# Audio tower kernel: the projected tokens stay in frame order, frame by frame in the last convolution groups, with the first normalisation folded into the projection

**Trace summary.** One profiled execution on the slowest core, in us unless ns is written; L12 is line 12 of the kernel. 1 busy time (PEld: TensorE's weight loads), 2 busy tenths in 40 slices (PEclk: granted clock), 3 DMA queues, 4 the chain that ended last, 5 costly groups with the idle time before them and its releaser, 6 DMA issues.

```text
span 556.5 us, 11594 instructions
## 1 busy us (share of the span) xinstructions
PE 529.2 (95%) x4105; PEld 499.1 (90%) x4105; DVE 319.4 (57%) x708; ACT 281.1 (51%) x429; POOL 281.9 (51%) x343
## 2 busy tenths in 40 slices
PE   5888999999999999999999998988999999999997
PEld 3778999999999999999999998887588889999997
DVE  4568667676767676757544557526389756221212
ACT  1456667676766666676744576523256444111211
POOL 2473848484848575666343797524034500055444
PEclk9999999999999999999999999999999999999999
DMA  6200000000000000000034000012000020500001
GB/s 178 79 2 1 2 2 0 0 0 0 0 0 0 0 0 0 0 0 0 1 134 207 1 2 1 1 40 90 1 2 1 2 85 2 229 1 0 1 0 44
DMA packets 6151, 15.43 MB, mean 28 GB/s; under 512 B 1216, under 2 KB 4831, under 8 KB 5352
## 3 DMA queue, kind: packets, MB, share of 16 engines
q1 hardware_dynamic: 6120, 15.00, 7.8%
HBM read 13.79 MB, written 1.20 MB: 27 GB/s over the span
## 4 chain that ended last, share of the span: by engine, by line
PE 59%; issue 15%; POOL 14%; DVE 6%; ACT 4%; SPq 1%; POOLq 0%; DMA 0%; DVEq 0%; ACTq 0%
PE ps L607 17%; POOL rstd L1112 7%; PE ps L889 6%; PE ps L589 3%; PE ps L652 3%; POOL vare L1109 3%; PE ps L615 3%; PE ps L617 3%; PE ps L616 3%; PE ps L556 2%; PE ps L868 2%; PE ps L872 2%; PE ps L869 2%; PE ps L870 2%; PE ps L871 2%
## 5 line engine op out<-in xcount | busy, mean ns | idle before, releaser
L607 PE MATMUL ps<-shared,x 128*128 128x128 f32 (+1 forms) x792 | 125.3, 307 | 0.5 <-ACT x L941 0.5
L934 ACT ACTIVATE sq<-ps 128x512 f32<-128x512 f32 (+3 forms) x107 | 60.1, 562 | 117.4 <-PE ps L617 71.4
L607 PEld LDWEIGHTS ps<-shared,x 128*128 128x128 f32 x792 | 110.4, 191 | 6.1 <-ACT x L941 0.7
L1112 POOL TENSOR_TENSOR rstd<-vare,neg_half 128x4 f32<-128x4 f32 (+3 forms) x107 | 103.1, 963 | 9.7 <-POOL vare L1109 2.6
L1243 DVE TENSOR_REDUCE var<-sq 128x4 f32<-128x512 f32 (+3 forms) x107 | 67.9, 635 | 42.2 <-ACT sq L934 42.0
L1109 POOL TENSOR_TENSOR vare<-var,eps 128x4 f32<-128x4 f32 (+3 forms) x107 | 27.9, 261 | 126.7 <-DVE var L1243 126.7
L607 PE MATMUL ps<-shared,early 128*128 128x128 f32 x672 | 89.6, 275 | 0.9 <-ACT early L941 0.7
L607 PEld LDWEIGHTS ps<-shared,early 128*128 128x128 f32 x672 | 83.2, 192 | 1.5 <-ACT early L941 0.9
L1104 POOL TENSOR_TENSOR rstd<-vare,neg_half 128x10 f32<-128x10 f32 x40 | 78.6, 1968 | 7.6 <-DVE vare L1216 6.2
L1250 DVE TENSOR_TENSOR yn<-ps,rstd 128x512 f32<-128x512 f32 (+3 forms) x107 | 68.3, 638 | 13.2 <-POOL rstd L1112 13.1
L941 ACT ACTIVATE x<-ps,col 128x512 f32<-128x512 f32 (+3 forms) x96 | 71.4, 744 | 5.2 <-PE ps L652 5.1
(11 more groups left out here) (184 smaller groups left out, 920.7 us busy)
## 6 DMA issues: line engine op xcount, KB each, us to landing
x<-gate_table SPq DMA_DIRECT2D x1, 3072.0 KB, 10.4
shared<-in_down SPq DMA_DIRECT2D x1, 1728.0 KB, 7.0
wg_a<-in_gate SPq DMA_DIRECT2D x1, 1152.0 KB, 5.4
wg_b<-in_gate SPq DMA_DIRECT2D x1, 1152.0 KB, 8.8
wu_a<-in_up SPq DMA_DIRECT2D x1, 1152.0 KB, 11.1
wu_b<-in_up SPq DMA_DIRECT2D x1, 1152.0 KB, 13.4
shared<-in_x SPq DMA_DIRECT2D x2, 450.0 KB, 6.0
shared<-in_conv_w SPq DMA_DIRECT2D x1, 640.0 KB, 7.8
```

The costliest lines, as they stand in the source:

```text
L607: return nc.tensor.matmul(prod[g.bank][:, P * t:P * (t + wide)], src[:, P * frame:P * frame + P], cw[:, base + block:base + block + wide, ...
L934: nc.scalar.activation(sq[:, g.par, 0:g.tiles * P], prod[g.bank][:, 0:g.tiles * P], ACT.Square, scale=P ** -0.5).then_inc(sq_done, 1)
L1112: pool.tensor_tensor(rstd[:, g.par, 0:t], vare[:, g.par, 0:t], neg_half[:, 0:t], ALU.pow).then_inc(rstd_done, 1)
```

**Timings so far.**

| | before |
|---|---|
| time, median of 3 runs | 558.33 us (556.56 to 558.4) |
| the profiled execution's own time | 558.27 us |
| its span | 556.5 us |
| PE (TensorE) busy | 529.2 us, 95% |
| DVE (VectorE) busy | 319.4 us, 57% |
| POOL (GpSimd) busy | 281.9 us, 51% |
| ACT (ScalarE) busy | 281.1 us, 51% |
| mean granted TensorE clock | 1.0 of full speed |
| chain that ended last, by engine | PE 59%, issue 15%, POOL 14%, DVE 6%, ACT 4% |

**Reference program.**

```python
for w, g, b, s in zip(conv_ws, ln_gs, ln_bs, strides):        # 7 layers
    h = gelu(layernorm(conv1d(h, w, s)) * g + b)
norm_h = layernorm(h) * fln_g + fln_b                          # over 128 channels
h = norm_h @ proj_w + proj_b                                   # 128 -> 192
h = h + attention(layernorm(h))                                # 12 heads, width 16; over 192
h = h + ffn(layernorm(h))                                      # 8 experts, top 2, and a shared one
```

**Modification.** The gain of the first (final-layer) normalisation is multiplied into the projection weights on the chip, the mean over the channels is taken out of the weights by a product with a matrix of ones, and its shift goes into the bias. So each frame is projected straight from its GELU output `x6`, and the factor 1/std is applied to the projected frame. The projected frames stay in frame order (128 partitions) through the normalisation over 192, and are brought into clip order only by the copies of the turned result. Frames are handled in batches of 4, 1 and 1, the first two between the last convolution groups. The weights are prepared at groups 80 to 83. The residual `h1`, which attention adds later in clip order, is written to memory frame by frame and read back. What was done at the end for all six frames (see the removed lines) is gone; the numbers of fillers at these places change too.

```diff
+FOLD_AT = 80
...
+BATCHES = ((0, 4), (4, 5), (5, 6))
+PROJ_RSTD, LN1_RSTD = (1, 2, 5), (3, 4, 6)
+LN2_RSTD = 6
...
+        def turned_frame(f):
+            return ps[:, 5, P * f:P * f + P] if f < 4 else ps[:, f - 4, 0:P]
+        def projected(f):
+            bank, at = ((6, 0), (6, E), (3, 0), (3, E), (5, 0), (2, 0))[f]
+            return ps[:, bank, at:at + E]
+        def turned_tokens(k):
+            n = BATCHES[k][1] - BATCHES[k][0]
+            if k == 0:
+                return ps[:, 5, 0:n * P], ps[0:E - P, 6, 0:n * P]
+            a, b = ((3, 0), (1, 2))[k - 1]
+            return ps[:, a, 0:P], ps[0:E - P, b, 0:P]
...
+            for k, (first, end) in enumerate(BATCHES):
+                sp.wait_ge(h1_made, end)
+                for f in range(first, end):
+                    for h in range(2):
+                        sp.dma_start(h1_moved.rearrange("(b h j) e -> j h b e", h=2, j=NF)[f, h],
+                                     h1_frames[CLIPS * h:CLIPS * h + CLIPS, f, :]).then_inc(h1_out, 16)
+            sp.wait_ge(h1_out, 2 * NF * 16)
+            sp.dma_start(h1, h1_moved.rearrange("(a p) e -> p a e", p=TT)).then_inc(h1_in, 16)
             sp.wait_ge(act_done, GROUPS)
...
+            def turn_frames(k):
+                first, end = BATCHES[k]
+                pe.wait_ge(act_done, BATCH_GROUP[k] + 1)
+                for f in range(first, end):
+                    last = nc.tensor.transpose(turned_frame(f), x6[:, P * f:P * f + P], id_f[:, :])
+                last.then_inc(frames_turned, 1)
+            def project(k):
+                first, end = BATCHES[k]
+                pe.wait_ge(fold_ready, 2)
+                for f in range(first, end):
+                    if f == 2:
+                        pe.wait_ge(norm_done, GROUPS - 3)
+                    if f == 4:
+                        pe.wait_ge(frame_stats, 1)
+                    last = nc.tensor.matmul(projected(f), x6[:, P * f:P * f + P], proj_g[:, :], start=True, stop=True)
+                last.then_inc(frames_projected, 1)
+            def turn_tokens1(k):
+                first, end = BATCHES[k]
+                pe.wait_ge(ln1_norm, end)
+                for f in range(first, end):
+                    a, b = (t[:, P * (f - first):P * (f - first) + P] for t in turned_tokens(k))
+                    nc.tensor.transpose(a, y1[:, f, 0:P], id_f[:, :])
+                    last = nc.tensor.transpose(b, y1[:, f, P:E], id_f[:, :])
+                last.then_inc(ln1_turned, 1)
             for k, g in enumerate(TAIL):
                 while turned_to <= max(g.fed):
                     turn_group(every[turned_to - BEFORE_TAIL + 2])
                     turned_to += 1
+                if g.n == GROUPS - 2:
+                    project(0)
                 if g.n >= GROUPS - 2:
                     keep_clock(4, 7)
+                if g.n == FOLD_AT + 1:
+                    pe.wait_ge(fold_scaled, 2)
+                    nc.tensor.matmul(ps[:, 7, 0:E], ones[:, :], proj_g[:, :], start=True, stop=True)
+                    nc.tensor.matmul(ps[:, 7, 2 * P:2 * P + E], shift_cols[:, :], proj_sb[:, :],
+                                     start=True, stop=True).then_inc(fold_summed, 1)
                 multiply(g)
-                if g.n >= GROUPS - 3:
-                    keep_clock(6, 7)
+                if g.n == GROUPS - 3:
+                    turn_frames(0)
+                if g.n == GROUPS - 2:
+                    turn_group(every[turned_to - BEFORE_TAIL + 2])
+                    turned_to += 1
+                    keep_clock(8, 7)
+                    turn_frames(1)
+                    project(1)
+                    keep_clock(4, 7)
                 while turned_to <= g.n - 2:
                     turn_group(every[turned_to - BEFORE_TAIL + 2])
                     turned_to += 1
-            while turned_to < GROUPS - 1:
-                turn_group(every[turned_to - BEFORE_TAIL + 2])
-                turned_to += 1
-            def turn_frames(part):
-                pe.wait_ge(act_done, FLN_FED[part] + 1)
-                pe.wait_ge(norm_done, GROUPS - BANKS + part + 1)
-                a, b = FLN_PARTS[part]
-                for j in range(a, b):
-                    last = nc.tensor.transpose(ps[:, FLN_BANK[part], P * (j - a):P * (j - a) + P], x6[:, P * j:P * j + P], id_f[:, :])
-                last.then_inc(fln_turned, 1)
-            keep_clock(5, 7)
+            keep_clock(10, 7)
             turn_group(TAIL[-1])
-            turn_frames(0)
-            turn_frames(1)
-            keep_clock(12, 7)
-            for part, (a, b) in enumerate(FLN_PARTS):
-                pe.wait_ge(fln_norm, part + 1)
-                for j in range(a, b):
-                    last = nc.tensor.transpose(ps[:, 5 + part, P * (j - a):P * (j - a) + P],
-                                               sq[:, part, P * (j - a):P * (j - a) + P], id_f[:, :])
-                last.then_inc(fln_back, 1)
-            keep_clock(6, 7)
-            pe.wait_ge(fln_done, 2)
-            pe.wait_ge(proj_in, 32)
-            for a in range(NT):
-                o = ps[0:TT, 4 + a // 2, E * (a % 2):E * (a % 2) + E]
-                last = nc.tensor.matmul(o, nT[:, TT * a:TT * a + TT], proj_sb[:, :], start=True, stop=True)
-                if a % 2:
-                    last.then_inc(proj_done, 1)
-            def turn_tokens(which, t, bank_a, bank_b):
-                pe.wait_ge(ln_norm, NT * which + 4 * (t + 1))
+            turn_tokens1(0)
+            turn_frames(2)
+            project(2)
+            turn_tokens1(1)
+            keep_clock(18, 7)
+            turn_tokens1(2)
...
-            keep_clock(16, 3)
-            turn_tokens(0, 0, 0, 2)
-            keep_clock(3, 3)
-            pe.wait_ge(h1_ready, NT // 2)
-            pe.wait_ge(yTa_ready, 1)
-            pe.wait_ge(yTb_ready, 1)
+            pe.wait_ge(yTa_ready, len(BATCHES))
+            pe.wait_ge(yTb_ready, len(BATCHES))
             for g in range(QKV_FIRST):
-                if g == 3:
-                    turn_tokens(0, 1, 1, 3)
                 qkv(g)
...
-            ordered = nT.rearrange("p (b h j) -> p j h b", h=2, j=6)
-            for part, (a, b) in enumerate(FLN_PARTS):
-                act.wait_ge(fln_back, part + 1)
-                for j in range(a, b):
-                    last = nc.scalar.activation(ordered[:, j, :, :],
-                                                ps[:, 5 + part, P * (j - a):P * (j - a) + P].rearrange("p (h b) -> p h b", h=2),
-                                                ACT.Identity, bias=col[:, 15:16], scale=col[:, 7:8])
-                last.then_inc(fln_done, 1)
             nc.scalar.activation(table_warm[:, :], neg_half[:, 0:1], ACT.Exp)
-            def copy_tokens(which, t, bank):
+            for k in range(len(BATCHES)):
+                act.wait_ge(ln1_turned, k + 1)
+                nc.scalar.activation(by_clip(yT_a, k), by_frame(turned_tokens(k)[0]), ACT.Copy).then_inc(yTa_ready, 1)
...
+                if g.n == GROUPS - 3:
+                    rstd_frames(0)
+                if g.n == GROUPS - 2:
+                    rstd_frames(1)
+                    rstd_frames1(0)
+            rstd_frames1(1)
+            rstd_frames(2)
+            rstd_frames1(2)
+            pool.wait_ge(ln1_norm, NF)
             pool.memset(vext, 1.0).then_inc(v_ones, 1)
-            for t in range(2):
-                rstd_tokens(2 + t, ln_stats, 2 * t + 2, TT, 4 * t, 4 * t + 4)
...
+            def stats_frames(k):
+                dve.wait_ge(frames_turned, k + 1)
+                for f in frames_of(k):
+                    last = nc.vector.bn_stats(stat[:, f, :], turned_frame(f))
+                last.then_inc(frame_stats, 1)
+            def join_frames(k, stats):
+                dve.wait_ge(stats, 2 * k + 1)
+                for f in frames_of(k):
+                    last = nc.vector.bn_aggr(mv[:, f, :], stat[:, f, :])
+                last.then_inc(stats, 1)
+            def scale_frames(k, some=None):
+                dve.wait_ge(frames_projected, k + 1)
+                dve.wait_ge(tok_rstd, PROJ_RSTD[k])
+                for f in frames_of(k, some):
+                    nc.vector.scalar_tensor_tensor(h1_frames[:, f, :], projected(f), rtok[:, f:f + 1], proj_b_sb[:, :],
+                                                   ALU.mult, ALU.add).then_inc(h1_made, 1)
+            def stats_frames1(k, some=None):
+                for f in frames_of(k, some):
+                    dve.wait_ge(h1_made, f + 1)
+                    last = nc.vector.bn_stats(stat[:, f, :], h1_frames[:, f, :])
+                if f == BATCHES[k][1] - 1:
+                    last.then_inc(ln1_stats, 1)
+            def norm_frames(k, some=None):
+                dve.wait_ge(tok_rstd, LN1_RSTD[k])
+                for f in frames_of(k, some):
+                    nc.vector.tensor_scalar(y1[:, f, :], h1_frames[:, f, :], mv[:, f, 0:1], rtok[:, f:f + 1],
```

(198 more changed lines are left out.)

19 lines of the change are left out of this document (11 added, 8 removed).

**Forecast.** A relay between TensorE products and GELUs, then a lone chain behind the last GELU, was taken to bound the kernel around the change. 2.5 + 2.0 - 8.5 - 0.9 = -4.9 us gave 553.4 us, range 549.5 to 557.5.

**Effect.** Change in run time: -1.3%.

| | before | changed |
|---|---|---|
| time, median | 558.37 us (556.56 to 558.4) | 550.73 us (549.73 to 551.6) |
| ratio, 95% interval | | 0.9865 [0.9843, 0.9888] |
| the profiled execution: time / span | 558.27 / 556.5 us | 551.6 / 549.8 us |
| PE (TensorE) busy | 529.2 us | 523.4 us |
| granted TensorE clock, mean | 1.0 | 1.0 |

The kernel is faster by 1.35%. So stretches are compared from the start of group 80's product onward.

What follows compares the result with a forecast made beforehand.

Steps and rivals of the forecast that it cites:

- A relay, not a full engine, bounds the end of the tail; what is carried early is hidden there: In the last convolution groups each TensorE product waits for a GELU just before; five frames' normalisations go before the last GELU.
- Behind the last GELU 8.5 us are saved: From last GELU's end to first Q product, 15.3 us shrink to an estimated 6.8 us with one frame's chain left.
- The chain of one frame: Behind the last GELU: about 5 us of steps, estimated at 6.8 us because 18 fillers precede the last turn.
- The last GELU is pushed back by about 2 us: In the last groups, four projections (1.4 us), longer fillers and VectorE's early-frame work delay the last GELU about 2 us.
- Preparing the weights costs 2.5 us: At the weight preparation TensorE waits for VectorE after the preceding group's reduction; with scaling and two sums it loses 2.5 us.
- The claim that nothing takes such a loss up: At the weight preparation TensorE has no slack, so its 2.5 us loss counts in full.
- Token turns gone from the Q and K products, 0.9 us: The second set of token turns leaves the Q and K products: 0.7 us plus a little waiting, 0.9 us saved.
- The trip through memory hides behind attention: The rest, including the projected tokens' trip through memory, should hide behind attention; no time was charged for it.
- The strongest case against: VectorE's inserted 7.4 us and GpSimd's 2.2 us of powers fall between the last groups, giving 561 us; slower had chance 0.11.

**Why the forecast of a faster kernel held, and where its sum was off.**

The main cause of the gain: five of the six output frames are carried through both normalisations while the last convolution groups still run, instead of all six behind the last GELU. From the start of the last GELU to the first Q product it was 15.72 us and is 6.47 us. With the new, shorter chain kept and all six frames put back behind the GELU it was 12.46 us, and that kernel took 556.90 us against 558.29, ratio 0.9986 [0.9965, 1.0007]. So of the 9.25 us, 5.99 come from the overlap and 3.26 from the steps that are gone.

The forecast was 553.4 us, 4.9 us less. The profiled executions, counted from where the two kernels begin to differ (the start of group 80's product), give 6.95 us less (263.89 to 256.94), and the medians 7.6. The 6.95 us are 9.25 behind the last GELU and 0.65 at the Q and K products, less 2.25 for preparing the weights and 0.74 for the later last GELU, and 0.04 at the end. The steps of the forecast:

- *A relay, not a full engine, bounds the end of the tail; what is carried early is hidden there.* Right in direction, not for all of it. TensorE was 95% busy by the page before, but much of it near the end was fillers: one run of 32 filler instructions behind the last GELU took 3.73 us. Of the work put between the last groups, 0.74 us showed in the time.
- *Behind the last GELU 8.5 us are saved.* 9.25 us were. The chain of one frame was put at 6.8 us from the GELU's end to the first Q product and took 6.01 (375.92 to 381.93). Two errors of opposite sign lie in the 6.8 us. The chain without fillers was put at about 5 us and took 5.62 in the kernel without the 18 fillers. That those fillers stand in line before the last turn was right, but they were charged 1.8 us and cost 0.4: without them the first Q product came 0.39 us sooner.
- *The last GELU is pushed back by about 2 us.* This is the step that was most wrong. With the delay from preparing the weights taken off, it is 0.74 us. Group 104 starts undelayed, group 105 0.39 us late and group 106 0.92 us late (the products start at 362.62, 367.17 and 372.40, against 360.12, 364.28 and 368.98 before, less 2.50 us of earlier delay). The forecast added up the new work and took nothing off for what it replaced. The four projections did cost 1.30 us (364.98 to 366.28; 1.4 was forecast), but ahead of them the four turns of frames (0.60 us) replaced fillers of 1.50 us, so group 102's turn came 0.91 us sooner (363.60 less 2.50 against 362.01). That leaves the 0.39 us. The next 0.53 us come from fillers, one turn and one projection ahead of group 105's turn, which started 0.68 us after its input was ready (370.61 to 371.29) and before 0.06 us after it (367.75 to 367.81). Behind group 106, 0.18 us come back: before, fillers had held the last turn from 371.47, when its input was ready, to 371.91; now the wait is 0.07 us (375.04 to 375.11), while the input itself comes 0.15 us later behind the product. The reductions of groups 105 and 106 on VectorE start about as long after the product as before (1.51 and 0.98 us; 1.54 and 0.98 before), so its passes over the early frames ran in its idle time.
- *Preparing the weights costs 2.5 us.* 2.25 us, 1.33 of it a wait for VectorE. Its two steps ended 0.36 us behind the reduction (297.38 against 297.02), where 0.7 was forecast. The claim that nothing takes such a loss up was tested: with TensorE's two sums of the weights one group later the wait was gone, preparing the weights cost 0.66 us, and 1.66 us less passed from group 80 to the end.
- *Token turns gone from the Q and K products, 0.9 us.* 0.65 us (9.39 to 8.74).
- *The trip through memory hides behind attention.* Right by the trace: the twelve writes land 2.0 us (median) after their issue, the read back is issued at 381.08 and lands 4.9 us later, at 386.0, and the first addition that needs it starts at 415.83. The time from the first scores to the end is 159.13 us, 159.17 before.

So the forecast stood 2 us on the cautious side: 1.26 us by the push of the last GELU, where turns that took the place of fillers were charged in full, 0.75 by the chain behind it and 0.25 by the weights, less 0.25 at the Q and K products. The strongest case against, that all inserted vector and power work lands between the last groups and the kernel takes 561 us, would have needed those engines to have no idle time there; VectorE had stood idle for 2.82 us before group 105's reduction and for 2.21 us before group 106's.

The fillers that remain can't simply go. With the 18 ahead of the last turn left out, TensorE stood idle for 3.42 us, the granted clock then fell to 0.58 as a mean from 380 to 385 us, which is mostly the lower level, 1.2 GHz, a product there took 1.49 us against 0.81, and the kernel took 553.37 us. In a kernel with all six frames late and too few fillers it fell to 0.50, and it took 12.80 instead of 8.74 us from the first Q product to the first scores. The Trainium skill, "TensorE: Matmul & The Clock Gate", section "Part 1: The HAM clock gate", says that the array's clock has a lower, 1.2 GHz state to which it returns when idle, and a busy one of 2.4 GHz. The traces agree with these two levels, by the 1.49 and 0.81 us.

**What to carry to other kernels.**

Where a chain of small steps stands behind the last unit of a pipeline, ask which of its inputs were ready long before, and carry those through the chain in the pipeline's last gaps. Here that was worth 5.2 us net (5.99 us behind the last GELU, less 0.75 ahead of it), while making the chain itself shorter was worth 3.9 us (3.26 there and 0.66 at the Q and K products), of which preparing the weights took 2.25 back.

To price inserted work, look at what it replaces. Four turns in the place of 12 filler instructions cost nothing and brought the next turn 0.9 us forward; the four projections behind them cost their 1.3 us. A full stretch, such as groups 80 to 83, has no such room: there a wait for another engine, 1.6 us in all, was lost to the end of the kernel, and asking for the result one group later avoided it.

When an experiment moves work off TensorE, read its granted clock first: gaps of 1.5 and 1.1 us in one run cost 4.1 us at the products behind, nearly as much as the 5.2 us that were to be measured.

**What the runs showed of the hardware beyond expectation.**

The price of an idle TensorE comes later than the idle time. In the run without the 18 fillers the clock was still 1.00 through the gap and the first product (0.88 us), and the lower level lasted over the next six products, in the first and the last of them in part (1.32 and 1.18 us, 1.49 between): 3.4 us lost, with TensorE busy all the while. In the run with six late frames and too few fillers no single gap was longer than 1.51 us (one of 1.51, ten short turns, one of 1.11), yet the clock fell as well: the turn behind the second gap took 0.47 us, the one behind the first 0.33. The memory traffic beside these products is not what slowed them: with the clock kept at 1.00 they took 0.81 us while the DMA engines were 90% busy.
